# Expert down products over 128 + 64 features, with the last 64 of two halves in the two halves of the array

### What does this kernel compute?

```python
x = x + xattn0(layernorm(x), ctx)          # B, S, E = 4, 512, 512
x = x + ffn0(layernorm(x))                 # the change is here
x = x + xattn1(layernorm(x), ctx)
x = x + ffn1(layernorm(x))

def ffn0(x):                               # 2048 tokens, 512 features
    scores = sigmoid(x @ router_w.T)       # 16 experts, the best 4 per token
    for e, (gu_w, d_w) in experts:         # inner width 192
        g, u = split(x @ gu_w.T)
        acc += c[e] * (silu(g) * u @ d_w.T)
    return acc + silu(x @ sg_w.T) * (x @ su_w.T) @ sd_w.T    # a shared expert
```

### What does the change do?

The 192 features of a half are no longer 2 x 96 but 128 + 64. The 64 of both halves of a tile share one transposed block: the first half's in its upper 64 rows, the second's in its lower 64. The down products of a half are three matmuls over 128 rows; the six over 64 rows are done for both halves in the odd half's product, alternating between the upper and the lower rows of the array. So the first half's result is complete only with the second's, and ScalarE evicts both in the even steps, after that step's weight split. The last 64 rows of the down weights are loaded twice, by four DMAs in place of one.

```diff
-        dn_raw = a3("dn_raw", [FH, 2, 2, E])
+        dn_raw = a3("dn_raw", [P, 2, 2, E])          # FH = 96, FR = 64, P = 128, FI = 192
...
-            return 32 * (i + m // 2 + 1 - skipped)
+            return 80 * (i + m // 2 + 1 - skipped)
...
-                sp.dma_start(dn_raw[:, p], downT[bass.ds(e, 1)].rearrange("o p j f -> p (o j) f")).then_inc(ew_loaded[p], 16)
+                down = downT[bass.ds(e, 1)].rearrange("o p j f -> p (o j) f")
+                sp.dma_start(dn_raw[0:FH, p, 0], down[:, 0]).then_inc(ew_loaded[p], 16)
+                sp.dma_start(dn_raw[FH:P, p, 0], down[0:P - FH, 1]).then_inc(ew_loaded[p], 16)
+                sp.dma_start(dn_raw[0:FR, p, 1], down[P - FH:, 1]).then_inc(ew_loaded[p], 16)
+                sp.dma_start(dn_raw[FR:P, p, 1], down[P - FH:, 1]).then_inc(ew_loaded[p], 16)
...
-                y_keep(i, k - 1, stored)                       # ScalarE, end of its step
+                if k % 2 == 0:
+                    y_keep(i, k - 2, stored)
+                    y_keep(i, k - 1, stored)
...
-                dve.wait_ge(hT_e, done(u - 2))
-                dve.tensor_tensor(hh[:, q], sg[:, q], pB[:, q, FI:2 * FI], ALU.mult).then_inc(hh_e, 1)
+                dve.wait_ge(hT_e, done(u - 2 + (q == 0)))
+                if q == 0:
+                    dve.tensor_tensor(hh[:, 0:FI], sg[:, 0], pB[:, 0, FI:2 * FI], ALU.mult).then_inc(hh_e, 1)
+                else:
+                    dve.tensor_tensor(hh[:, FI:FI + FR], sg[:, 1, P:FI], pB[:, 1, FI + P:2 * FI], ALU.mult)
+                    dve.tensor_tensor(hh[:, FI + FR:2 * FI], sg[:, 1, 0:P], pB[:, 1, FI:FI + P], ALU.mult).then_inc(hh_e, 1)
...
-                for c in range(2):
-                    ins = pe.transpose(pC[0:FH, 0, c * P:(c + 1) * P], hh[:, q, c * FH:(c + 1) * FH], ident[:, :])
+                ins = pe.transpose(pC[:, 0, q * P:(q + 1) * P], hh[:, 2 * P * q:2 * P * q + P], ident[:, :])
+                if q == 1:
+                    ins = pe.transpose(pC[:, 0, 2 * P:3 * P], hh[:, P:2 * P], ident[:, :])
...
-                product3(pD[:, q], [((h_hi[:, q, c], h_lo[:, q, c]), (dn_hi[:, wp, c], dn_lo[:, wp, c])) for c in range(2)]).then_inc(dn_e, 1)
+                pe.matmul(pD[:, q], h_hi[:, q], dn_hi[:, wp, 0], start=True, stop=False)
+                pe.matmul(pD[:, q], h_hi[:, q], dn_lo[:, wp, 0], start=False, stop=False)
+                pe.matmul(pD[:, q], h_lo[:, q], dn_hi[:, wp, 0], start=False, stop=False)
+                if q == 1:
+                    for n, (h_, d_) in enumerate(((h_hi, dn_hi), (h_hi, dn_lo), (h_lo, dn_hi))):
+                        for r in range(2):
+                            rows = slice(FR * r, FR * (r + 1))
+                            ins = pe.matmul(pD[:, r], h_[rows, 2], d_[rows, wp, 1], start=False, stop=n == 2)
+                            if n == 2:
+                                ins.then_inc(dn_e, 1)
```

More of the change, by code:

```diff
@@ L42 @@
 FH = FI // 2
+FR = FI - P
 MT = 256
@@ L239, in build @@
         gu_raw = a3("gu_raw", [P, 2, KC, 2 * FI])
-        dn_raw = a3("dn_raw", [FH, 2, 2, E])
+        dn_raw = a3("dn_raw", [P, 2, 2, E])
         gu_hi = a3("gu_hi", [P, 2, KC, 2 * FI], F32R)
         gu_lo = a3("gu_lo", [P, 2, KC, 2 * FI], F32R)
-        dn_hi = a3("dn_hi", [FH, 2, 2, E], F32R)
-        dn_lo = a3("dn_lo", [FH, 2, 2, E], F32R)
+        dn_hi = a3("dn_hi", [P, 2, 2, E], F32R)
+        dn_lo = a3("dn_lo", [P, 2, 2, E], F32R)
         in_tile = Arena(nc, a3.at)("in_tile", [P, HB, TOPK, P], F16)
@@ L249, in build @@
         sg = a3("sg", [P, 2, FI])
-        hh = a3("hh", [P, 2, FI])
-        h_hi = a3("h_hi", [FH, 2, 2, P], F32R)
-        h_lo = a3("h_lo", [FH, 2, 2, P], F32R)
+        hh = a3("hh", [P, 2 * FI])
+        h_hi = a3("h_hi", [P, 3, P], F32R)
+        h_lo = a3("h_lo", [P, 3, P], F32R)
         yo = a3("yo", [P, 2, E])
@@ L403, in hots, with h_blocks, h_cols @@
             return range(max(0, min(first, NT)), max(0, min(first + HOTS, NT)))
+        def h_blocks(q):
+            return slice(0, 1) if q == 0 else slice(1, 3)
+        def h_cols(q):
+            return slice(0, P) if q == 0 else slice(P, 3 * P)
         def kept(i, m):
@@ L892, in h_split @@
                 act.wait_ge(dn_e, done(u - 2, 3))
-                act.activation(flat(h_hi[:, q]), pC[0:FH, 0, 0:2 * P], ACT.Copy).then_inc(h_hi_e, 1)
+                act.activation(flat(h_hi[:, h_blocks(q)]), pC[:, 0, h_cols(q)], ACT.Copy).then_inc(h_hi_e, 1)
             def y_keep(i, k, stored):
@@ L940, in _ @@
             h_split(0, HALVES - 1)
+            y_keep(0, HALVES - 2, True)
             y_keep(0, HALVES - 1, True)
@@ L1281, in h_split @@
                 dve.wait_ge(h_hi_e, done(u))
-                dve.tensor_tensor(flat(h_lo[:, q]), pC[0:FH, 0, 0:2 * P], flat(h_hi[:, q]).bitcast(F32), ALU.subtract).then_inc(h_lo_e, 1)
+                dve.tensor_tensor(flat(h_lo[:, h_blocks(q)]), pC[:, 0, h_cols(q)], flat(h_hi[:, h_blocks(q)]).bitcast(F32), ALU.subtract).then_inc(h_lo_e, 1)
             x_split(0, 0)
```

### What did one profiled run look like?

The page is one execution under the profiler, slowest core; times in us unless marked ns, Lnnn a source line. Parts: engine busy times, 40 slices in busy tenths (PEclk is TensorE's granted clock), DMA queues, the critical chain, the costliest instruction groups (busy, mean ns, idle before and its releaser), DMA issues.

```text
span 1508.5 us, 21863 instructions
## 1 busy us (share of the span) xinstructions
PE 1275.8 (85%) x7439; PEld 1081.1 (72%) x7439; DVE 734.2 (49%) x1173; ACT 585.9 (39%) x1010; POOL 681.7 (45%) x416
## 2 busy tenths in 40 slices
PE   5547628878899999999980866799999999999998
PEld 2236618767789988998870754688888888888887
DVE  4359996478344444444436898632222222222222
ACT  1446622425566666666641433322112121121211
POOL 0089933413677767777647782213213131331311
PEclk9878975789999999999995887899999999999999
DMA  7088620220688888888867561201011010100002
GB/s 235 22 247 249 170 65 3 110 64 15 206 258 266 269 253 265 257 262 260 250 207 222 171 191 47 114 1 43 1 42 42 0 42 0 42 0 0 0 28 84
DMA packets 80244, 188.52 MB, mean 125 GB/s; under 512 B 10848, under 2 KB 27232, under 8 KB 80192
## 3 DMA queue, kind: packets, MB, share of 16 engines
q1 hardware_dynamic: 67552, 146.40, 30.8%
q0 software_dynamic: 12640, 41.43, 9.2%
HBM read 154.25 MB, written 33.55 MB: 124 GB/s over the span
## 4 chain that ended last, share of the span: by engine, by line
PE 59%; DVE 9%; DMA 7%; issue 3%; ACT 2%; POOL 1%; SPq 1%; DVEq 0%; ACTq 0%
PE pB L1484 8%; PE pB L1485 8%; PE pB L1486 8%; PE pA L1484 4%; PE pA L1485 4%; PE pA L1486 4%; PE pD L1484 4%; PE pD L1486 4%; PE pD L1485 4%; DMA Ys<-yo 4%; DVE X L1338 2%; PE pA L1625 2%; DMA dn_raw<-downT 2%; PE pC L1485 2%; PE pC L1486 2%
## 5 line engine op out<-in xcount | busy, mean ns | idle before, releaser
L751 POOL TENSOR_TENSOR fh_lo<-fh,fh_hi 128x512 fp32r<-128x512 f32 x64 | 81.6, 1298 | 399.1 <-ACT fh_hi L1002 399.1
L677 POOL TENSOR_TENSOR gu_lo<-gu_raw,gu_hi 128x1536 fp32r<-128x1536 f32 x49 | 171.0, 3490 | 124.9 <-ACT gu_hi L869 124.9
L1443 DVE TENSOR_TENSOR fh<-fsg,pB 128x512 f32<-128x512 f32 x64 | 44.0, 687 | 320.7 <-ACT fsg L998 320.7
L998 ACT ACTIVATE fsg<-pA 128x512 f32<-128x512 f32 x64 | 38.4, 600 | 403.7 <-PE pB L1486 403.7
L1484 PE MATMUL pB<-gu_hi,x_hi 128*128 128x384 f32 x440 | 160.9, 366 | 4.2 <-DVE x_lo L1271 4.2
L1485 PE MATMUL pB<-gu_lo,x_hi 128*128 128x384 f32 x440 | 150.9, 343 | 0.0
L1486 PE MATMUL pB<-gu_hi,x_lo 128*128 128x384 f32 x440 | 150.6, 342 | 0.0
L697 POOL DMA_INDIRECT xr<-Xt,rowtok x94 | 120.9, 1286 | 21.4 <-issue 18.5
L903 ACT ACTIVATE yo<-pD 128x512 f32<-128x512 f32 x110 | 65.7, 597 | 117.6 <-PE pD L1486 117.3
L1277 DVE TENSOR_TENSOR hh<-sg,pB 128x192 f32<-128x192 f32 x110 | 38.9, 353 | 131.4 <-ACT sg L887 131.4
L1484 PE MATMUL pA<-f_hi,w_hi 128*128 128x512 f32 x256 | 100.1, 391 | 0.0
(11 more groups left out here) (269 smaller groups left out, 3246.6 us busy)
## 6 DMA issues: line engine op xcount, KB each, us to landing
gu_raw<-gate_upT SPq DMA_DIRECT2D x49, 768.0 KB, 5.6
Ys<-yo SPq DMA_DIRECT2D x94, 256.0 KB, 4.6
dn_raw<-downT SPq DMA_DIRECT2D x49, 384.0 KB, 6.8
Mb<-M_dram SPq DMA_DIRECT2D x8, 2048.0 KB, 11.9
X<-x SPq DMA_DIRECT2D x4, 1024.0 KB, 12.0
ctxTb<-ctxT SPq DMA_DIRECT2D x4, 1024.0 KB, 13.3
cx<-ctx SPq DMA_DIRECT2D x16, 256.0 KB, 6.1
WQb<-W_dram SPq DMA_DIRECT2D x16, 256.0 KB, 5.6
```

The source lines that it names most:

```text
L677: pool.tensor_tensor(gu_lo[:, p], gu_raw[:, p], gu_hi[:, p].bitcast(F32), ALU.subtract).then_inc(gw_lo, 1)
L751: pool.tensor_tensor(fh_lo[:, k % 2, j], fh[:, j], fh_hi[:, k % 2, j].bitcast(F32), ALU.subtract).then_inc(fh_lo_ready, 1)
L1443: dve.tensor_tensor(fh[:, j], fsg[:, j], pB[:, j], ALU.mult).then_inc(fh_ready, 1)
```

### How long did it take before?

| | |
|---|---|
| time, median of 3 | 1505.48 us (1500.82 to 1506.5) |
| profiled execution: its time, its span | 1510.67 us, 1508.5 us |
| PE busy | 1275.8 us, 85% |
| DVE, ACT, POOL busy | 734.2, 585.9, 681.7 us |
| expert products (first and last down matmul of the tiles) | 287 to 791 us of the span |
| weight loads gu_raw, dn_raw: KB, median us to landing | 768.0 KB, 5.6; 384.0 KB, 6.8 |

### Faster or slower?

Change in run time: +11.5%.

The changed kernel takes 1680.54 us (median; 1678.74 to 1682.34), against 1504.85 us before: ratio 1.1154, 95% interval 1.1123 to 1.1184. It is 175.7 us slower.

What follows compares the result with a forecast made beforehand. TensorE was taken to bound the old kernel at 8.35 us a tile, and a one-tile load loop of 11.65 us the changed one. The 3.3 us more, over 44 loads, make 145 us; forecast 1648 us, range 1590 to 1705 us.

Steps and rivals of the forecast that it cites:

- The gain would be lost to a loop of one tile: Routed stage: load, split, eviction, store, load once per tile outweighs the matmul saving; 1648 us, chance of slower 0.91.
- Split to store 2.37 us, store to load 1.68 us: Two stretches of the loop over ScalarE and SyncE, lengths taken from the old kernel's trace.
- Four more issues at 0.36 us: SyncE's weight load: issues after the first add 0.36 us if only the first counts, 1.44 us if all do.
- The down weights land in 6.7 us: Weight load in the loop: time from issue to landing, 6.7 us; the extra 128 KB a tile lengthen it a little.
- the slower pace relieves the DMA engines: DMA engines, 86% busy before: the slower tiles ease their load; no size given.
- forecast middle of 11.65 us a tile: Length of the one-tile loop in the routed stage, the middle of 11.1 to 12.2 us.
- 8.35 us for a tile before: Old routed stage, TensorE the limit: 345 matmuls at 48 a tile make 7.2 tiles in a 60 us stretch.
- 3.3 us more a tile after: Routed stage: 11.65 us less 8.35 us a tile; over 44 loads issued inside the stage, 145 us.
- TensorE may get a lower clock: TensorE, idle some 4 us a tile, may be clocked lower, but is off the loop; no size given.
- Were TensorE to stay the limit, 30 us would come through: Routed stage: loads land early enough and 0.69 us a tile is saved over 44 tiles; 1475 us, chance of faster 0.06.

### Why was the prediction right, and which of its sums were off?

The main cause of the 175.7 us: SyncE issues stores and weight loads in program order, and the change lets ScalarE evict a tile's first half only after it has split the next tile's weights. That half's store stands ahead of the next load. So a load cannot be issued before the load ahead of it has landed and been split, and the tile takes 12.41 us in place of 8.54. With the load issued ahead of the two stores, and nothing else altered, the changed kernel took 1500.78 us in place of 1680.54 us; with the late eviction alone put into the old kernel it took 1593.5 us (one run), 88 us over 1505.86. With one DMA for the down weights in place of the four the changed kernel took 1593.4 us (one run). So about half of the loss, 88 us, is the loop as such, and the other half, 87 us, comes with the four DMAs, which are issued on that loop.

- *The gain would be lost to a loop of one tile; slower, at 1648 us.* The loop was named before it was seen, and the runs with the load ahead of the stores and with the late eviction alone show it. It can be read from the code alone: follow what each queue does in order, and ask for every wait how many tiles ago it was released. Before, the first half's eviction came one step earlier and the loop spanned two tiles.
- *Split to store 2.37 us, store to load 1.68 us.* Measured 2.39 and 1.74 us. Steps that the change left in order kept their durations here.
- *Four more issues at 0.36 us, so 0.36 to 1.44 us for them, and 11.1 to 12.2 us a tile.* This term was mis-sized. 0.36 us is the busy time of one issue in the old kernel; the issues of a load start 0.51 to 0.67 us apart, 2.29 us from the first to the last in the mean, and all of them lie on the loop, since the split waits for all five DMAs. The old kernel's trace had the spacing already: its two issues start 0.54 us apart, at 761.99 and 762.53 us. The tile came out at 12.41 us, above the interval. With one DMA of 512 KB in place of the four the kernel took 87 us less. Four pieces of the same sizes in the old kernel, with their 128 KB more a tile, cost 10.5 us; there the loop spans two tiles and has room.
- *The down weights land in 6.7 us, and the slower pace relieves the DMA engines.* The direction held: the DMA share fell from 0.86 to 0.60, and in the two runs that have the loop and a single down DMA, that DMA landed 5.6 and 5.7 us after its issue. In the changed kernel some 6.0 us passed from the last issue to the next split. So against the forecast middle of 11.65 us a tile the issues were 1.4 us too short and the landing 0.7 us too long. That these two errors partly cancel is luck; without it the total, 1648 us against 1680.5 us, would have been further off.
- *8.35 us for a tile before, 3.3 us more a tile after.* By the spacing of the loads a tile took 8.54 us before: the 345 matmuls counted were those of the fullest of the five stretches of 60 us between 420 and 720 us, the others having 331 to 342. The difference was 3.87 us. The forecast's own sum, 44 x 3.3 us on 1505.5 us, gives 1651 us and not 1648, which changes nothing in the outcome.
- *TensorE may get a lower clock, but is off the loop.* The granted clock was 0.91 in the stretch from 480 to 540 us where it had been 1.00, with idle times of about 3 us in each tile; but TensorE was busy for only 43.7 of the 60 us, and the loop runs from one split to the next over ScalarE, SyncE and the DMA engines alone: 2.39 us to the store, 1.74 to the load, 2.29 over its issues, some 6.0 to the next split.
- *Were TensorE to stay the limit, 30 us would come through, at 1475 us.* This step was wrong, although it did not decide the outcome. With the load issued ahead of the stores TensorE is the limit, busy for 58.5 of 60 us, and 5 us come through. By the rows of one tile, three matmul slots of 0.23 us and a transpose of 0.11 us are saved, 0.80 us; 0.43 us (0.39 in the mean of 35 tiles) are lost because the even half's product, now three slots, ends before silu and the gate that run beside it, and 0.31 us around the change between matmuls of 128 and 64 rows. The Trainium skill, page "TensorEngine Tiling (Array Packing)", section "Tiling Modes", Key Properties, says that a change of the tiling mode drains the engine. By that rule the weight load of the first 64-row pair can't run under the matmul ahead of it. The trace agrees in that this weight load starts at 562.00 us, 0.33 us after that matmul's start, where other weight loads of the down product start together with the matmul ahead of them; no run of this case tests the drain by itself.

### What carries over to other kernels?

When a change moves a step later on one engine, follow every queue that works in program order behind it: a store that waits in front of a load turns the load's latency from something prefetched into something paid per tile. A cost that is mostly hidden in a loop of two tiles (10.5 us for four DMAs and 128 KB more a tile) is paid once the loop spans one (87 us for the four DMAs), so the order of the queue is to be mended before the pieces are. And a shorter matmul phase is worth only what it does not uncover: ask what ran under it.

### What did the runs show of the hardware that was not expected?

In the changed kernel SyncE's issues of one load start 0.51 to 0.67 us apart although each shows 0.33 to 0.54 us of busy time, so five in a row take 2.21 to 2.37 us from first to last. In the kernel with the load ahead of the stores, pairs of fp32r matmuls on the upper and lower 64 rows share a slot of 0.22 to 0.23 us with 512 columns; each change between 128 and 64 rows goes with about 0.1 us more, and about as much again goes to the first pair. The profile page's chain of work for the changed kernel put 16% of the span on the landing of a store, although ScalarE sat idle ahead of none of the 78 evictions between 420 and 900 us that could have waited for one.
